# A cross-attention and MLP layer on one core: a padded stationary for the turn of the maxima, and the first weighing placed behind the second shift

## What was changed

It has two parts. The first replaces `n_parts` by a view into `n_wide`, a tile of 144 bf16 columns per tile p that VectorE fills with zeros at the start; the matmul of half m now takes columns 16m to 16m + 127 as its stationary (128 columns instead of 16) and writes all 128 partitions of bank4. The 16 partitions that ScalarE reads hold what they held. The second moves `weigh(b, 0)` in the middle step from behind `fc_chunk(c, 0)` to directly behind `shift(b, 1)`, ahead of the wait for `z2_split`. Line numbers of the changed kernel are 3 to 7 higher.

```diff
-        n_parts = [sb(f"n_parts{p}", [P, KC, N_PARTS, H // KC], BF16) for p in range(TT)]
+        n_wide = [sb(f"n_wide{p}", [P, N_PARTS * H + P - N_PARTS * H // KC], BF16) for p in range(TT)]
+        n_parts = [n_wide[p][:, 0:N_PARTS * H].rearrange("p (m k h) -> p m k h", m=KC, k=N_PARTS) for p in range(TT)]
...
+        n_turn_ps = bank4[:, 0, 0:KC * P]
         n_t_ps = bank4[0:N_PARTS * H // KC, 0, 0:KC * P]
...
             def first_step(a):
+                for n in n_wide:
+                    ve.memset(n[:], 0.0).then_inc(n_wide_zeroed, 1)
+                dve.wait_ge(n_wide_zeroed, TT)
                 ve.memset(ones_bd[:], 0.0).then_inc(ones_zeroed, 1)
...
                 for m in range(KC):
-                    last = mm(n_t_ps[:, P * m:P * m + P], n_parts[p][:, m, :, :].rearrange("p k h -> p (k h)"), ident_b[:],
+                    first = N_PARTS * H // KC * m
+                    last = mm(n_turn_ps[:, P * m:P * m + P], n_wide[p][:, first:first + P], ident_b[:],
                               start=(m == 0), stop=True, skip_group_check=True)
...
                 shift(b, 1)
+                weigh(b, 0)
 
                 pe.wait_ge(z2_split, c.count(1, 1))
                 if first_full(c):
                     pe.wait_ge(w_split["fc"], 1)
                 fc_chunk(c, 0)
-                weigh(b, 0)
                 pe.wait_ge(hid_made, c.count(2, 2))
                 fc_chunk(c, 1)
```

More of the change, by code:

```diff
@@ L227, in build @@
         mask_ready = sem("mask_ready")
+        n_wide_zeroed = sem("n_wide_zeroed")
         vb_repeated = sem("vb_repeated")
```

## The computation

```python
residual = hidden_states                       # 32 sequences of 64 rows, D = 256
x = layer_norm(hidden_states, ln1_w, ln1_b)
q = (x @ q_w + q_b)                            # H = 16 heads of 16
k = (encoder_hidden_states @ k_w + k_b)
v = (encoder_hidden_states @ v_w + v_b)
scores = jnp.where(mask, einsum('bhqd,bhkd->bhqk', q, k) * scale, mask_value)
attn = softmax(scores, axis=-1)
out = einsum('bhqk,bhkd->bhqd', attn, v)
hidden = out @ cproj_w + cproj_b + residual
y = layer_norm(hidden, ln2_w, ln2_b)
y = gelu(y @ fc_w + fc_b)                      # 256 -> 1024
return hidden + (y @ proj_w + proj_b)          # 1024 -> 256
```

## Baseline

| | |
|---|---|
| runs shown | 235.68, 236.17, 238.47 us; median 236.17 |
| profiled execution | 235.78 us |
| its span | 234.0 us (1.78 us lie around it) |
| mean granted TensorE clock | 0.993 of full |
| TensorE busy | 214.8 us, 92% of the span |
| VectorE, ScalarE, GpSimd busy | 173.0, 125.5, 92.4 us |
| chain that ended last | 64% TensorE, 9% DMA, 8% VectorE, 8% ScalarE, 7% issue |

### Profiler output for the unedited kernel

The page is one execution under the profiler, slowest core; times in us unless marked ns, Lnnn a source line. Parts: engine busy times, 40 slices in busy tenths (PEclk is TensorE's granted clock), DMA queues, the critical chain, the costliest instruction groups (busy, mean ns, idle before and its releaser), DMA issues.

```text
span 234.0 us, 8336 instructions
## 1 busy us (share of the span) xinstructions
PE 214.8 (92%) x3520; PEld 199.0 (85%) x3520; DVE 173.0 (74%) x376; ACT 125.5 (54%) x269; POOL 92.4 (39%) x101
## 2 busy tenths in 40 slices
PE   6768995697999999999999999999999999998995
PEld 6757974686999899998999899889998998897995
DVE  2587567586989768985988598967896569777571
ACT  3458466046824795279606962588248833561240
POOL 5445416429941285109520761247313621313300
PEclk9999999799999999999999999999999999999999
DMA  6957995920000581039301860068003900100101
GB/s 192 261 197 181 242 270 156 243 52 4 3 3 1 164 211 41 3 101 232 83 1 49 233 134 3 3 199 213 3 1 95 212 20 1 53 0 3 39 6 48
DMA packets 21979, 23.13 MB, mean 99 GB/s; under 512 B 1558, under 2 KB 20662, under 8 KB 21942
## 3 DMA queue, kind: packets, MB, share of 16 engines
q1 hardware_dynamic: 21008, 21.84, 36.3%
q10 hardware_dynamic: 934, 0.75, 1.1%
HBM read 7.62 MB, written 2.10 MB: 42 GB/s over the span
## 4 chain that ended last, share of the span: by engine, by line
PE 64%; DMA 9%; DVE 8%; ACT 8%; issue 7%; POOL 1%; ACTq 1%; SPq 1%; POOLq 0%
PE bank L1065 19%; PE bank L1067 15%; PE bank L1066 15%; PE bank L1142 7%; DMA stack_kq<-n_t 4%; DMA ctx_in<-in_ctx_t 4%; PE scores L1095 3%; ACT probs L614 2%; ACT parts L588 2%; PE bank L1082 2%; DVE z_lo L937 2%; PE bank L1209 1%; ACT z_hi L633 1%; POOL rs L557 1%; PE scores L1124 1%
## 5 line engine op out<-in xcount | busy, mean ns | idle before, releaser
L1065 PE MATMUL bank<-z_hi,fc_hi 128*128 128x256 f32 x128 | 37.8, 295 | 2.0 <-DVE z_lo L937 1.9
L1065 PE MATMUL bank<-proj_hi,g_hi 128*128 128x256 f32 x128 | 38.0, 297 | 1.7 <-DVE g_lo L891 1.6
L872 DVE RECIPROCAL recip<-bank 128x256 f32<-128x256 f32 x16 | 28.0, 1753 | 13.2 <-PE bank L1142 13.2
L1067 PE MATMUL bank<-proj_lo,g_hi 128*128 128x256 f32 x128 | 35.7, 279 | 0.0
L1067 PE MATMUL bank<-z_lo,fc_hi 128*128 128x256 f32 x128 | 35.7, 279 | 0.0
L1066 PE MATMUL bank<-proj_hi,g_lo 128*128 128x256 f32 x128 | 35.7, 279 | 0.0
L1066 PE MATMUL bank<-z_hi,fc_lo 128*128 128x256 f32 x128 | 35.7, 279 | 0.0
L557 POOL TENSOR_TENSOR rs<-ve,power 128x1 f32<-128x1 f32 x16 | 9.8, 614 | 52.6 <-DVE ve L852 52.6
L628 ACT ACTIVATE fc_raw<-bank,fc_bias 128x256 f32<-128x256 f32 x64 | 26.6, 469 | 5.6 <-PE bank L1067 5.5
L571 POOL TENSOR_TENSOR o_lo<-o,o_hi 128x256 fp32r<-128x256 f32 x16 | 16.5, 1029 | 30.7 <-ACT o_hi L621 30.6
L1065 PEld LDWEIGHTS bank<-z_hi,fc_hi 128*128 128x128 f32 x128 | 24.0, 187 | 3.9 <-DVE z_lo L937 2.5
(11 more groups left out here) (125 smaller groups left out, 578.1 us busy)
## 6 DMA issues: line engine op xcount, KB each, us to landing
stack_kq<-parts SPq DMA_DIRECT2D x48, 256.0 KB
x_in<-in_x SPq DMA_DIRECT2D x8, 256.0 KB, 3.2
ctx_in<-in_ctx_t SPq DMA_DIRECT2D x7, 256.0 KB, 3.7
out<-y SPq DMA_DIRECT2D x7, 256.0 KB, 2.2
fc_raw<-in_fc_w SPq DMA_DIRECT2D x1, 1024.0 KB, 9.9
proj_raw<-in_proj_w SPq DMA_DIRECT2D x1, 1024.0 KB, 10.0
ctx_in<-in_ctx_t ACTq DMA_DIRECT2D x1, 256.0 KB, 4.2
w_raw_q<-in_q_w SPq DMA_DIRECT2D x1, 256.0 KB, 4.8
```

Source lines behind the costliest of these rows:

```text
L872: ve.reciprocal(recip[:], bank7[:, 1, :, :]).then_inc(recip_made, 1)
L1065: mm(out_ap, a_hi, b_hi, start=first, stop=False, skip_group_check=True)
L1067: return mm(out_ap, a_hi, b_lo, start=False, stop=last, skip_group_check=True)
```

## Expected

TensorE, busy 92% of the span, was taken as the bound. The move's 3.16 us (1.14 + 2.3 - 0.28) and the turn's 0.5 made 3.7 off 235.78: 232.1 us, range 230.4 to 234.2.

## On the chip

Faster: a run takes 1.1% less time than it did.

| | median (lowest to highest), us | runs |
|---|---|---|
| before | 235.93 (234.05 to 238.47) | 4 |
| after | 232.49 (232.23 to 232.95) | 4 |

The ratio is 0.9891, with a 95% interval of 0.9849 to 0.9934: the change saves 3.4 us, and by the bound of 2% it counts as no change. The forecast was 232.1. The profiled execution of after took 232.38 us, with a span of 230.6.

What follows compares the result with a forecast made beforehand.

Steps and rivals of the forecast that it cites:

- Edges and stalls of the move: Middle steps: one pair of edges less, 0.19 us in each of six (1.14), and five stalls for z_lo gone (2.3).
- The margin of the second gelu: Middle step, from the second shift: ScalarE's second gelu done at 6.85 us, chunk 3 wanted at 7.10, margin 0.25.
- the rival that wanted 233.9: Second gelu late for chunk 3 as handovers eat the margin: 0.3 us per step, 1.8 in all; chance 0.13.
- The slower rival: VectorE's reciprocal stretched beside two GpSimd additions, making output and chunk 3 late; 240 at a 2.8 us stretch; chance 0.03.
- Step 1: First middle step, between second shifts: stall of 0.8, 0.07 and edges of 0.19 gained, less 0.28 us.
- I take 0.28 us off: First middle step: VectorE's 1.35 us instruction delays the second gelu to 63.1 to 63.2, chunk 3 wants 62.93.
- The turn: Full-width stationary: 0.43 instead of 0.64 us between dense matmuls; TensorE saves 2.3 us, 0.5 counted on the path.
- for the other three I take 0.1 each: Turns ahead of the second shift in three of five middle steps, limited by the DMA's landing: 0.3 us together.
- the six turns ahead of the second score give nothing: Turns ahead of the second score: no gain, as TensorE waits behind them for VectorE's low parts of the gelu.
- a landing time of 3.3 us: DMA of the maxima, from issue to second shift: up to 3.3 us in the good case, 3.31 without a stall.
- The sign that the prediction named for this: Profile after: more TensorE idle for the DMA ahead of the second shift, where the turn's gain goes.

Runs made afterwards that it cites:

- e2: The kernel after with the turn's stationary back at 16 columns from the old tiles, so only the weighing moved: 232.67 us, ratio 0.9897 to before.
- e12: e9 with VectorE's z of the next group placed behind the second chunk's parts, in the first middle step alone: 230.06 us, ratio 0.9783 to before.
- e9: The kernel after with its wide tiles allocated behind the MLP's operands, which keep their addresses of before: 231.58 us, ratio 0.9867 to before.
- e11: The kernel after run once more, unchanged, beside the address runs: 231.85 us, ratio 0.9882 to before.
- e1: The kernel after with the weighing left at its old place, so the padded stationary alone: 235.77 us, ratio 1.0026 to before.

## Afterwards

### Why the prediction was right, and where it was not

**Edges and stalls of the move, steps 2 to 6: right.** The terms were 0.19 for step 2 (the edges) and, for steps 3 to 6, 4 x 0.19 and the stalls of 1.1 + 4 x 0.07: 2.33 in all. The move alone (e2) gave 0.36, 0.48, 0.54, 0.44 and 0.65, 2.47 in all. All z_lo waits went, as argued from the earlier trace rows, and chunk 1 lost its edge.

**The margin of the second gelu: right to 0.01.** The chain over the earlier trace rows gave 6.85 and chunk 3 at 7.10 behind the shift; measured 6.91 and 7.15. No idle stands there, so the rival that wanted 233.9 did not come. The slower rival did not either: the reciprocal stayed at 1.75.

**Step 1: wrong.** "I take 0.28 us off" left 0.78 for it; e2 gave 0.07 and after 0.10. The prediction took VectorE's stretched instruction of 1.35 from the earlier trace rows and let everything behind it run at its old length. It asked of the reciprocal alone whether it would stretch at its new time, and not of the rounding and the z behind it, which did, by 1.41 us; the price appeared as a wait of 0.98 one product later. In e12, with the z moved away, step 1 is 0.88 shorter than before. That includes about 0.2 of the turn, so 0.6 to 0.7 of the 0.78 was there to be had.

**The turn: its size right, its place on the path wrong.** 0.43 against 0.41 measured. But "for the other three I take 0.1 each" and "the six turns ahead of the second score give nothing" made 0.3 of what is 0.23 in a step (e2 to e9), and 1.27 in all behind the first second shift. The first error was to read a landing time of 3.3 us as a floor from a shift that did not wait: the earlier trace rows says only that it had landed by then. In after the issue stands at 101.77 and the shift at 104.84 without idle, 3.07 us:

```profile
101.77 0.63 ACTq L608 DMA_DIRECT2D stack_kq<-n_t  x1
```

The sign that the prediction named for this, more idle for the DMA ahead of the second shift, did not come but in step 2 (0.36 us in after and 0.11 in e11, for 0.26). The second error was to spread the waits for g_lo over all six turns: the earlier trace rows has three of them, and only the fourth and sixth middle step had one. In steps 2 to 5 of after there is none. So the two parts are not additive. Alone, the padding gives nothing (e1, behind the z_lo wait); once the move has taken that wait away, it pays 0.23 us per step.

**Not in the prediction at all:** the move of the MLP's operands by 448 bytes, which costs 0.4 to 0.7 us in the changed kernel by the sums. In terms of the sums, 2.50 from the move, 1.27 from the turn, less 0.55, is 3.2 us; the prediction's terms for the same stretch were 3.16 and 0.3. The total came out at 232.5 against 232.1 because a step 1 that failed, a turn that was undersized and an unseen cost nearly cancel. Right by its sum, it was right by its own steps for five steps of six.

### What to carry to other kernels

A start without a wait in front of it bounds a transfer from above only: never take it for the time that the transfer needs. When work moves forward on one engine, list everything that then runs beside another engine's stretch, also the operations behind the one that moved; what nobody needs soon can be moved out of it. And test two edits together as well as apart: a saving that disappears into a wait alone can be real once another edit has removed that wait.

### What the hardware showed that I had not expected

- A stationary of 64 columns between ones of 128 costs as much as one of 16 (0.66 and 0.64 us per turn); only the full 128 brings 0.41.
- 448 bytes more in front of the MLP's operands made 34 of their matmuls take 4.03 to 4.04 us in every step, instead of 3.86 in some steps and 4.00 in others, and 192 bytes did the same. That is 1 to 5 ns each. The cause stays open; only the placement of before was seen faster.
- Cutting GpSimd's 4.62 us operation into four took 5.07 us in all, freed one VectorE instruction and stretched others: the wait grew from 0.98 to 1.62.
- An extra pair of edges inside chunk 0 cost 0.30 to 0.37 us. Three distances of its own rows make 0.31 of it; the one that is easily missed is the wait between the last small matmul and the dense one behind it (0.11).
